# A decoder with two expert layers: the first expert weights become the stationary operand, ScalarE copies them ahead, and the mixer gets two extra matmuls a step

### Which function is being tuned?

```python
# x is 128 x 64 x 128, 8192 tokens of 128 values
def _L0_ffn_ref(x, Wg, W1, W2, W3):                      # 8 experts, two per token, 256 hidden
    scores = jnp.einsum('bsd,ed->bse', x, Wg)
    topk_scores, topk_idx = jax.lax.top_k(scores, k)
    topk_probs = jax.nn.softmax(topk_scores, axis=-1)
    h1 = jnp.einsum('bsd,efd->bsef', x, W1)
    h2 = jnp.einsum('bsd,efd->bsef', x, W2)
    hidden = jax.nn.silu(h1) * h2
    expert_out = jnp.einsum('bsef,edf->bsed', hidden, W3)
    onehot = jax.nn.one_hot(topk_idx, scores.shape[-1], dtype=x.dtype)
    gating = jnp.einsum('bsk,bske->bse', topk_probs, onehot)
    return jnp.einsum('bse,bsed->bsd', gating, expert_out)
...
def _L1_xattn_ref(x, w1, w2):                            # the mixer
    h = jnp.einsum('eth,efh->etf', x, w1)
    g = jax.nn.gelu(h, approximate=True)
    return jnp.einsum('etf,efh->eth', g, w2)
...
def _L1_ffn_ref(x, Wr, br, W1, b1, W2, b2):              # 8 experts, one per token, 512 hidden
    xt = x.reshape(-1, Hd)
    logits = xt @ Wr + br
    probs = jax.nn.softmax(logits, axis=-1)
    gate = jnp.max(probs, axis=-1)
    idx = jnp.argmax(probs, axis=-1)
    h1 = jnp.maximum(jnp.einsum('th,ehf->etf', xt, W1) + b1[:, None, :], 0.0)
    ye = jnp.einsum('etf,efh->eth', h1, W2) + b2[:, None, :]
    onehot = jax.nn.one_hot(idx, n_exp, dtype=xt.dtype)
    y = jnp.einsum('te,eth->th', onehot, ye) * gate[:, None]
...
x = _layernorm(x + _L0_attn_ref(x, ...))                 # causal attention, 16 heads
x = _layernorm(x + _L0_xattn_ref(x, ctx_1024, ctx_1024, mask, ...))
x = _layernorm(x + _L0_ffn_ref(x, ...))
x = _layernorm(x + _L1_attn_ref(x, ...))                 # a memory updated token by token
x = _layernorm(x + _L1_xattn_ref(x, ctx_1024, ctx_1024))
x = _layernorm(x + _L1_ffn_ref(x, ...))
```

### Which lines change?

The first product of both expert stages is split into four matmuls of 128x128. The weights are now the stationary operand and the tokens the moving one, so that the hidden values come out with the hidden index on the partitions, as the second product needs them; the transposes of the hidden rows, their PSUM banks and ScalarE's pass over them go. The stationary weights come from a new buffer `w_now`: ScalarE copies the 512 columns of the expert of the tile that is three ahead into it, right behind its copy of that tile's tokens, and so reads the list of experts itself. In top-1 the bias is now a value per partition, read as a broadcast along the tokens, and ScalarE's Relu reads the biased sums from SBUF. The first bias is loaded as 32 rows of 128 values, turned once at the end of the mixer, and no longer broadcast to all partitions by a transfer. The mixer's step on TensorE gets two extra matmuls (`spin`, bf16, 512 columns) whose result nothing reads, and halfway TensorE also waits until the counts of the routing have been read.

```diff
@@ -807,7 +807,7 @@
         part = lambda first, n, inner: self.weights[:, first:first + n].rearrange("p (e m) -> p e m", m=inner)
         self.w_up = part(0, up, H_UP)
         self.w_down = self.weights[:, up:up + down].rearrange("p (e c m) -> p e c m", c=self.FC, m=P)
-        self.b_up = None if top2 else part(up + down, up, H_UP)
+        self.b_up = None if top2 else part(up + down, E_N * 4, 4)
...
-    def experts_from(engine):
+    def experts_from(engine, ahead):
 
         held = []
 
         def look(i):
-            first, count = (0, 2) if i.c == -2 else (i.n, 8 if i.static and i.c + 10 > kind.ALL else 10)
-            if i.c == -2 or i.c >= 0 and i.c % 8 == 0:
+            if i.c < -ahead:
+                return None, None
+            early = i.c < 0
+            if early and i.c == -ahead or not early and i.c % 8 == 0:
+                first = 0 if early else i.n
+                count = ahead if early else min(8 + ahead, kind.ALL - i.c) if i.static else 8 + ahead
                 held[:] = nc.values_load_multi_w_load_instructions(
                     expert_of[0:1, bass.ds(first, count)], engines=(engine,), min_val=0, max_val=7,
                     skip_runtime_bounds_check_because="route() counts at most seven")[1]
-            at = i.c % 8 if i.c >= 0 else i.c
-            return (held[at] if i.c >= 0 else None), (held[at + 2] if at + 2 < len(held) and i.c >= -2 else None)
+            if early:
+                return None, held[i.c + ahead]
+            at = i.c % 8
+            return held[at], (held[at + ahead] if at + ahead < len(held) else None)
...
         act1 = sb("act1", [P, 2, HID]) if top2 else None
-        h = sb("h", [P, 2, HID])
-        ht = sb("ht", [P, 2, FC, P])
+        sums = None if top2 else sb("sums", [P, 2, HID])
+        w_now = sb("w_now", [P, 2, H_UP])
+        h = sb("h", [P, 4, FC, P])
...
-        xt_ps, up_ps, ht_ps, y_ps = ([ps(f"{n}{i}", [P, 512]) for i in range(2)] for n in ("xt", "up", "ht", "y"))
+        xt_ps, up_ps, y_ps = ([ps(f"{n}{i}", [P, 512]) for i in range(2)] for n in ("xt", "up", "y"))
...
 
         @block.tensor
         def _(pe):
-            look = experts_from(mybir.EngineType.PE)
+            look = experts_from(mybir.EngineType.PE, 0)
 
             def step(i):
-                e_now, e_ahead = look(i)
+                e_now = look(i)[0]
                 t = i + 3
                 if t.exists():
                     n, slot, uses = four(t)
@@ -1110,56 +1117,54 @@
                 t = i + 2
                 if t.exists():
                     pe.wait_ge(x_copied, t.count())
-                    if t.after(2):
-                        pe.wait_ge(h_ready, t.count(less=2))
-                    nc.tensor.matmul(up_ps[t.slot(2)][:, :], xt[:, t.slot(2), :], w_up[:, bass.ds(e_ahead, 1), :], start=True, stop=True)\
-                        .then_inc(up_ready, 1)
-                t = i + 1
+                    pe.wait_ge(w_taken, t.count())
+                    if t.after(2):
+                        pe.wait_ge(h_ready if top2 else biased, t.count(less=2))
+                    for c in range(4):
+                        mm = nc.tensor.matmul(up_ps[t.slot(2)][:, c * P:(c + 1) * P], w_now[:, t.slot(2), c * P:(c + 1) * P], xt[:, t.slot(2), :],
+                                              start=True, stop=True)
+                    mm.then_inc(up_ready, 1)
+                t = i
                 if t.exists():
                     pe.wait_ge(h_ready, t.count())
-                    if t.after(2):
-                        pe.wait_ge(h_copied, t.count(less=2))
-                    for c in range(FC):
-                        tr = nc.tensor.transpose(ht_ps[t.slot(2)][:, c * P:(c + 1) * P], h[:, t.slot(2), c * P:(c + 1) * P], k["ident"][:, :])
-                    tr.then_inc(h_turned, 1)
-                t = i
-                if t.exists():
-                    pe.wait_ge(h_copied, t.count())
                     if t.after(2):
                         pe.wait_ge(y_copied, t.count(less=2))
                     for c in range(FC):
-                        mm = nc.tensor.matmul(y_ps[t.slot(2)][:, 0:D], ht[:, t.slot(2), c, :], w_down[:, bass.ds(e_now, 1), c, :],
+                        mm = nc.tensor.matmul(y_ps[t.slot(2)][:, 0:D], h[:, t.slot(4), c, :], w_down[:, bass.ds(e_now, 1), c, :],
                                               start=(c == 0), stop=(c == FC - 1))
                     mm.then_inc(down_ready, 1)
             skewed(pe, step, 3, 0, kind)
...
         @block.scalar
         def _(act):
+            look = experts_from(mybir.EngineType.Activation, 3)
+
             def step(i):
+                e_ahead = look(i)[1]
                 t = i + 3
                 if t.exists():
                     act.wait_ge(x_turned, t.count())
                     if t.after(2):
                         act.wait_ge(up_ready, t.count(less=2))
                     act.copy(xt[:, t.slot(2), :], xt_ps[t.slot(2)][:, 0:P]).then_inc(x_copied, 1)
+                    act.copy(w_now[:, t.slot(2), :], w_up[:, bass.ds(e_ahead, 1), :].rearrange("p a n -> p (a n)")).then_inc(w_taken, 1)
                 t = i + 2
-                if t.exists() and top2:
-                    act.wait_ge(up_ready, t.count())
-                    if t.after(2):
-                        act.wait_ge(h_ready, t.count(less=2))
-                    act.activation(act1[:, t.slot(2), :], up_ps[t.slot(2)][:, 0:HID], ACT.Silu).then_inc(silu_ready, 1)
-                t = i + 1
-                if t.exists():
-                    act.wait_ge(h_turned, t.count())
-                    if t.after(2):
-                        act.wait_ge(down_ready, t.count(less=2))
-                    act.activation(ht[:, t.slot(2), :, :].rearrange("p c n -> p (c n)"), ht_ps[t.slot(2)][:, 0:HID],
-                                   ACT.Copy if top2 else ACT.Relu).then_inc(h_copied, 1)
+                if t.exists():
+                    if top2:
+                        act.wait_ge(up_ready, t.count())
+                        if t.after(2):
+                            act.wait_ge(h_ready, t.count(less=2))
+                        act.activation(act1[:, t.slot(2), :], up_ps[t.slot(2)][:, 0:HID], ACT.Silu).then_inc(silu_ready, 1)
+                    else:
+                        act.wait_ge(biased, t.count())
+                        if t.after(4):
+                            act.wait_ge(down_ready, t.count(less=4))
+                        act.activation(h[:, t.slot(4), :, :].rearrange("p c n -> p (c n)"), sums[:, t.slot(2), :], ACT.Relu).then_inc(h_ready, 1)
             skewed(act, step, 3, 0, kind)
 
...
@@ -1211,14 +1216,19 @@
                 t = i + 2
                 if t.exists():
                     s2 = t.slot(2)
-                    dve.wait_ge(silu_ready if top2 else up_ready, t.count())
-                    if t.after(2):
-                        dve.wait_ge(h_turned, t.count(less=2))
                     if top2:
-                        dve.tensor_tensor(h[:, s2, :], up_ps[s2][:, HID:2 * HID], act1[:, s2, :], ALU.mult).then_inc(h_ready, 1)
+                        dve.wait_ge(silu_ready, t.count())
+                        if t.after(4):
+                            dve.wait_ge(down_ready, t.count(less=4))
+                        dve.tensor_tensor(h[:, t.slot(4), :, :].rearrange("p c n -> p (c n)"), up_ps[s2][:, HID:2 * HID], act1[:, s2, :], ALU.mult)\
+                            .then_inc(h_ready, 1)
                     else:
-                        dve.tensor_tensor(h[:, s2, :], up_ps[s2][:, :], b_up[:, bass.ds(e_ahead, 1), :].rearrange("p a n -> p (a n)"), ALU.add)\
-                            .then_inc(h_ready, 1)
+                        dve.wait_ge(up_ready, t.count())
+                        if t.after(2):
+                            dve.wait_ge(h_ready, t.count(less=2))
+                        dve.tensor_tensor(sums[:, s2, :].rearrange("p (c n) -> p c n", n=P), up_ps[s2][:, :].rearrange("p (c n) -> p c n", n=P),
+                                          b_up[:, bass.ds(e_ahead, 1), :].rearrange("p a c -> p (a c)").unsqueeze(2).to_broadcast([P, 4, P]), ALU.add)\
+                            .then_inc(biased, 1)
...
+        raw_b = sb("raw_b", [4 * E_N, P])
...
                 if i.static and i.c == 4:
                     sp.dma_start(f.w_up[:, :, :], f.a["W1"].rearrange("e h f -> h e f")).then_inc(f.weights_in, 16)
                     sp.dma_start(f.w_down[:, :, :, :], f.a["W2"].rearrange("e (c f) h -> f e c h", f=P)).then_inc(f.weights_in, 16)
-                    sp.dma_start(f.b_up[:, :, :].rearrange("p e h -> p (e h)"),
-                                 f.a["b1"].rearrange("(a e) h -> a (e h)", a=1).to_broadcast([P, E_N * H_UP])).then_inc(f.weights_in, 16)
+                    sp.dma_start(raw_b[:, :], f.a["b1"].rearrange("e (c f) -> (e c) f", f=P)).then_inc(f.weights_in, 16)
                     sp.dma_start(f.b_down[:, :, :].rearrange("p e h -> p (e h)"),
```

(24 more changed lines are left out.)

### What does the profiler show before the change?

How to read it: one execution, slowest core, us unless ns; L and a number is a source line. 1 busy time by engine, 2 the same in 40 slices (tenths; PEclk the granted TensorE clock), 3 DMA queues, 4 the chain that set the end, 5 groups by cost and what they waited for, 6 DMA issues and landing times. The chain is left out here.

```text
span 2164.2 us, 59281 instructions
## 1 busy us (share of the span) xinstructions
PE 1386.1 (64%) x17468; PEld 1032.3 (48%) x17500; DVE 1450.4 (67%) x5174; ACT 994.8 (46%) x2992; POOL 999.5 (46%) x1543
## 2 busy tenths in 40 slices
PE   6999984799877649999304998000003676499960
PEld 4777762577656526666202775000003565377640
DVE  4999982688877543356443665699996587644655
ACT  4777762577756425555202554333334464333320
POOL 3666662455568767066472443111113355651336
PEclk9999995999999869999756999555556797799985
DMA  1222221311112124244221221200002321232222
GB/s 43 74 72 70 72 63 47 100 50 53 44 52 68 54 70 125 81 118 131 71 66 48 65 61 52 115 1 0 1 1 87 123 73 58 73 90 59 82 75 71
DMA packets 219329, 143.84 MB, mean 66 GB/s; under 512 B 22316, under 2 KB 207158, under 8 KB 218550
## 3 DMA queue, kind: packets, MB, share of 16 engines
q1 hardware_dynamic: 206902, 117.02, 18.5%
q0 software_dynamic: 12288, 25.19, 3.8%
HBM read 78.01 MB, written 55.67 MB: 62 GB/s over the span
## 5 line engine op out<-in xcount | busy, mean ns | idle before, releaser
L1089 POOL DMA_INDIRECT ffn_run_yg<-expert_outputs,ffn_source x192 | 185.9, 968 | 186.1 <-DMA expert_outputs<-ffn_run_y 121.0
L1115 PE MATMUL ffn_run_up_ps<-ffn_weights,ffn_run_xt 128*128 x448 | 235.9, 609 | 0.0
L884 POOL DMA_INDIRECT tokens_by_expert<-ffn_x_all,ffn_dest x192 | 192.9, 1005 | 73.3 <-issue 46.4
L1832 PE MATMUL mixer_m_ps<-mixer_mine,mem_state_coef 128*64 128x64 f32 x4 | 0.5, 334 | 303.7 <-DVE mixer_off_in L1958 303.7
L1131 PE MATMUL ffn_run_y_ps<-ffn_weights,ffn_run_ht 128*128 x1216 | 174.2, 277 | 0.1
L1559 POOL TENSOR_TENSOR recur_rho<-recur_var_eps_new,k_half 128x1 f32<-128x1 f32 x64 | 34.7, 542 | 267.9 <-DVE recur_var_eps_new L1649 267.9
L1131 PEld LDWEIGHTS ffn_run_y_ps<-ffn_weights,ffn_run_ht 128*128 128x128 f32 x1216 | 155.1, 193 | 0.4 <-issue 0.3
L1218 DVE TENSOR_TENSOR ffn_run_h<-ffn_run_up_ps,ffn_run_act 128x256 f32<-128x256 f32 x144 | 61.1, 425 | 132.5 <-ACT ffn_run_act L1150 130.5
L1156 ACT ACTIVATE ffn_run_ht<-ffn_run_ht_ps 128x256 f32<-128x256 f32 (+1 forms) x224 | 102.2, 456 | 100.0 <-PE ffn_run_ht_ps L1123 100.0
L1832 PEld LDWEIGHTS mixer_m_ps<-mixer_mine,mem_state_coef 128*64 128x64 f32 x4 | 0.3, 206 | 303.8 <-DVE mixer_ones L1956 303.8
L1123 PEld LDWEIGHTS ffn_run_ht_ps<-k_ident,ffn_run_h 128*128 128x128 f32 x608 | 80.3, 142 | 133.2 <-issue 80.5
(11 more groups left out here) (362 smaller groups left out, 4842.2 us busy)
## 6 DMA issues: line engine op xcount, KB each, us to landing
ffn_run_x<-tokens_by_expert SPq DMA_DIRECT2D x56, 256.0 KB
expert_outputs<-ffn_run_y SPq DMA_DIRECT2D x56, 256.0 KB, 2.4
tokens_by_expert<-fill_zeros SPq DMA_DIRECT2D x144, 64.0 KB, 1.6
memory_rows<-products_row SPq DMA_DIRECT2D x16, 390.0 KB, 4.2
ffn_weights<-memory_rows SPq DMA_DIRECT2D x4, 1560.0 KB, 9.9
self_x<-in_x SPq DMA_DIRECT2D x64, 64.0 KB, 1.8
self_xr<-in_x SPq DMA_DIRECT2D x64, 64.0 KB, 1.9
x<-self_y SPq DMA_DIRECT2D x64, 64.0 KB, 1.5
```

The source lines that it names most:

```text
L884: pool.indirect_dma_start(xs[t // HALF], bass.IndirectOffsetOnAxis(ap=self.dest[:, r, t:t + 1], axis=0), self.x_all[:, t, :], None)\
L1089: pool.indirect_dma_start(yg[:, g % 4, n, m, :], None, rows, bass.IndirectOffsetOnAxis(ap=f.source[:, m, 4 * g + n:4 * g + n + 1], axis=0))\
L1115: nc.tensor.matmul(up_ps[t.slot(2)][:, :], xt[:, t.slot(2), :], w_up[:, bass.ds(e_ahead, 1), :], start=True, stop=True)\
```

### How long did it take before?

| what | value |
|---|---|
| median time | 2166.4 us |
| the profiled execution | 2165.99 us, span 2164.2 us |
| TensorE busy, over the span | 1386.1 us (64%) |
| VectorE busy | 1450.4 us (67%) |
| ScalarE busy | 994.8 us (46%) |
| GpSimd busy | 999.5 us (46%) |
| tiles of the top-2 stage, first product from | 791 us to about 1049 us |
| tiles of the top-1 stage | about 1891 us to 2098 us |
| mixer | about 1650 us to 1865 us |
| longest wait for TensorE in the mixer (VectorE, first sum) | 13.7 us |
| transfer of the broadcast first bias | 2048 KB, 21.3 us to landing |

### What did the forecast say?

TensorE was taken to set the pace in both expert stages; 2166 - 33 (top-1) - 27 (top-2) + 5 (allowance) + 14 (second extra pass) - 4 (clock) - 6 (transfer) = 2115 us, range 2090 to 2142.

### What happened to the run time?

Change in run time: -2.8%.

The changed kernel takes 2102.25 us, the median of eight runs (2099.34 to 2104.76), against 2162.93 us for the kernel before beside it. The ratio is 0.9719, with a 95% interval of 0.9701 to 0.9738: 61 us less. The profiled execution has a span of 2108.3 us, where before it was 2164.2 us. It took 2110.0 us, more than any of the eight, so differences of a few us between single profiles are no more than spread.

The account below looks back on a forecast made before the run.

Parts of the forecast that it names:

- The main mechanism: Both expert stages: TensorE sets the pace, and dropping hidden-row transposes saves 0.44 us a tile in top-1, 0.22 in top-2.
- the gain of the top-1 stage: Top-1 experts: 0.41 us less on each of 80 tiles, 33 us.
- the change of the mixer: Mixer: 14 us for the second extra pass, less some 4 us of low clock and about 6 us of stall.
- the price of the turned-round first product: Both expert stages: eight passes of 128 columns take 0.89 us, 0.03 more than now.
- ScalarE's copy of the weights stays in the shadow of TensorE: Top-2 tile: with a 0.60 us copy ScalarE takes 1.25 us, against about 1.44 on TensorE.
- top-2, 27 us forecast: Top-2 experts: 0.19 us less on each of 144 tiles, 27 us.
- the allowance of 5 us: Expert stages: 5 us taken off the gain for ScalarE's register loads and the ends of the stages.
- +14 for the second extra pass: Mixer: 512 columns of about 0.22 us ahead of the transposes lengthen each of 64 steps, 14 us.
- -4 for low clock won back: Mixer: the second extra pass may win back some 4 us of low clock.
- -6 for the shorter transfer: Mixer: without the 2 MB broadcast of the first bias, the stall on the context's transfer shortens by about 6 us.

### Why was the prediction right, and where its terms were off?

The forecast was 2115 us in a range of 2090 to 2142; the kernel takes 2102.25 us. The main mechanism is the one that was forecast. Two terms of the sum, the gain of the top-1 stage and the change of the mixer, came out far from their values, and that the total is nearer than they are is in part luck.

**The main cause: passes taken from TensorE in the expert stages.** In both stages TensorE works nearly back to back, so a tile costs about the sum of its passes. Without the transposes of the hidden rows a top-1 tile fell from 2.30 to 1.90 us, and a top-2 tile on average from 1.78 to 1.56. With those transposes alone put back, where nothing reads their result, the kernel took 2145.56 us, ratio 0.9930 to the kernel before, and the two stages were 42.7 us longer than in the changed kernel. With the mixer's extra passes taken out, the broadcast of the bias put back and the expert stages left as changed, it took 2114.1 us against 2163.36 before: 49 of the 61 us.

**Right: the price of the turned-round first product.** Eight passes of 128 columns were put at 0.89 us, by the second product, against 0.86 for two passes of 512 columns. They take 0.89. That ScalarE's copy of the weights stays in the shadow of TensorE held inside a block of eight tiles: it takes 0.62 us, and ScalarE was busy 73 of 100 us in top-2.

**Off: top-2, 27 us forecast, 31 measured.** Eight tiles went from 14.2 to 12.45 us, 1.75 less, where 8 x 0.19 makes 1.5. The block had 1.2 us beyond its passes before (14.2 less 8 x 1.63) and has 0.9 now (12.45 less 8 x 1.445, the sum of 0.11, 0.89 and half of 0.89), although ScalarE's reading of the list of experts came on top. With the transposes put back, this stage kept 7.0 us of its gain (246.3 us against 253.3 before). What made up the 1.2 us before was not isolated.

**Off: top-1, 33 us forecast, 21 measured.** 0.41 us on each of 80 tiles asks that every tile runs at TensorE's pace. Two things stood against it. At the head of each block ScalarE now reads the list of experts; its copy of the tokens comes 1.2 us late, and a block of eight has 0.9 us beyond its passes (16.1 less 8 x 1.90), where it had 0.2 (18.6 less 8 x 2.30). With ScalarE on a fixed expert, without that reading, the kernel took 2088.06 us, ratio 0.9675 against 0.9719 with it. These reads cost the two stages about 15 us (213.9 and 173.5 us in that profile, 223.6 and 178.4 with the reading), by the ratios 10; the allowance of 5 us for them and for the ends of the stages was too small. And in the last two blocks, where VectorE also combines gathered rows, eight tiles took 23.0 and 24.6 us before and take 23.2 and 22.4: 2 us gained of the 6.6 that 16 x 0.41 makes. The waits there show VectorE waiting for gathers and GpSimd, up to 3.5 us at a time. This second reading rests on the trace; no run took those waits away. The granted clock fell there as well (0.93 and 0.92 in the two blocks, 1.00 and 0.93 before). The 21 us are themselves uncertain: in the kernel before with only the mixer's extra passes added, the top-1 stage took 199.2 us with the same code that took 202.7.

**Wrong: the mixer, forecast 4 us slower, measured 9.4 us faster.** The sum was +14 for the second extra pass, -4 for low clock won back, -6 for the shorter transfer. The 9.4 us leave out 1.2 by which the extra passes delay the mixer's first memory product. The last term had the right size beside the extra passes: with the broadcast loaded as well, the four steps with the stall took 25.3 us against 20.0, and the mixer 5.9 us more. The step that failed is that the second pass lengthens each of 64 steps by its whole 0.22 us. Four steps at full clock take 10.3 to 10.6 us without the passes and 10.7 to 11.0 with them, 0.1 us a step, about 6 us in all. About half of the pass found room: the transpose behind it started 0.44 us after the product ahead of it, where it had been 0.22 to 0.35 us without the pass. And the clock given back was undervalued. Behind a stall the granted clock is 0.50, the lower of the two levels, 1.2 GHz, and a step takes 4.0 us. With only the passes added to the kernel before, four steps behind the stall went from 12.9 to 10.7 us and those behind the routing from 14.3 to 10.7, and the kernel took 2159.12 us against 2163.36, ratio 0.9983 (0.9967 to 0.9999). So the passes gave the kernel some 4 us net (0.2 to 7 by the interval) where 10 us of loss were forecast. Over the mixer the mean granted clock is 0.92 to 0.94 in the profiles of the five kernels with the passes and 0.85, 0.85 and 0.88 in the three without. Their worth varies: with the broadcast in place the changed kernel took 2107.15 us with them and 2114.1 without, at ratios of 0.9765 and 0.9769, which are the same. So does the transfer's: without the passes, leaving the broadcast out made the mixer 1.8 us shorter (205.1 against 206.9), with them those 5.9 us (200.6 against 206.5). Why the two parts are worth more together was not isolated.

"TensorE: Matmul & The Clock Gate" of the Trainium skill states in its section "The HAM clock gate" that the throttled clock is the default and that activity releases it. The windows behind the stall agree: with only the extra passes added to the kernel before, the clock is at 0.97 in the window of 5 us after the one in which work resumed, and without them at 0.50, 0.50 and 0.59 in the three windows after it.

The errors had opposite signs: top-1 gave 12 us less than its term, the mixer 13 us more and top-2 4 us more, and the 5 us of allowance had been counted besides, though the measured stages hold what it stood for. That the total missed by only 13 us is in part luck.

### What carries over to other kernels?

Where TensorE runs back to back, count passes and their columns per tile. A product whose result is wanted with its other index on the partitions is better made that way round: the transposes fall away, and four 128-column matmuls cost hardly more than one of 512 when their weight loads hide, 0.89 against 0.86 us here.

When tiles get shorter, price what happens once in a block separately, and the ends where another engine sets the pace. Here reading eleven register values on ScalarE took 0.6 us of every eight top-2 tiles, and the blocks in which VectorE waits for gathers gained only 2.0 of the 6.6 us that their shorter passes make.

A pass without use may be worth its time where stalls leave TensorE at half clock, if it lies in a wait of TensorE. Two of them a step were worth 4 us of 2163 here (ratio 0.9983, 0.9967 to 0.9999); measure it on the stretches at full clock and behind the stalls apart, as the two have opposite signs.

### What did the runs show of the hardware?

TensorE can look full and stay at the lower clock for long. Without the extra passes it was busy 4.58 of 5 us in three windows in a row behind the routing, at a granted clock of 0.50; with two bf16 passes of 512 columns a step more, the clock rose to 1.00 within about 10 us of the start. In the kernel before the clock differed from one execution to the next: 17 of them had mean granted clocks of 0.829 to 0.841 over the whole span and took 2156.71 to 2173.8 us, and 12 with the passes added 0.840 to 0.843 and 2156.34 to 2161.43 us.

A matmul of 32-bit values with 128 moving columns and 128x128 new weights took 0.111 us a pass, weight load included (eight in 0.89 us), and a pass of 512 columns 0.43 us, or 0.108 for 128 of them: the loads were hidden but for 0.003 us a pass at this shape, with PEld busy 94% of the time.
